# First round of the first feed-forward: its own order on VectorE, and a later wait for the last attention residual on TensorE

## The chip, the cores and the metric

The program runs on one core of one Trainium2 chip. The metric is the device time of one execution in microseconds (us). In the tables of the profile PE is TensorE's matmuls, PEld its weight loads, DVE VectorE, ACT ScalarE, POOL GpSimd. Each engine works through its own instructions in the order in which the program lists them and waits on semaphores for the others.

## The reference

Four blocks are applied one after the other to `x` of 32 x 128 tokens x 128 features in float32, each added to `x`: a cross-attention (two heads, keys from the tokens and from a context of 77 rows), a feed-forward with quantised operands, a second cross-attention, and a second quantised feed-forward. The change lies in the first feed-forward:

```
x = x + _L0_xattn_ref(ctx, layernorm(x), ...)
x = x + _L0_ffn_ref(layernorm(x), w_gate, w_up, w_down)

_act_quant(x): scale = 127 / max(|x| over the features of a token); round(x * scale) / scale
_L0_ffn_ref:   gate = silu(bitlinear(x, w_gate)); up = bitlinear(x, w_up)      (128 -> 512)
               bitlinear(gate * up, w_down)                                    (512 -> 128)
```

`bitlinear` quantises its input by token and uses weights of three values. So a token's 512 hidden values must be complete, and their largest absolute value known, before they can be rounded and multiplied by the down weights.

## The kernel before

The 32 batch items are worked in eight groups of four (`NG = 8`, `GT = 4`); an item is one tile of 128 tokens. The attention is a pipeline over groups, and its last group (7) ends while the first feed-forward's group 0 begins. The order on each engine is written out by hand, one list of calls per engine.

A round `n` of the first feed-forward (`f0_step(n)`, a function of its own on each engine) handles group `n`, tile by tile (j = 0 to 3):

- TensorE `gate_up(n, s, j)`: two products of 512 columns (L735, L736) into banks j % 2 and 2 + j % 2. From tile 2 on it waits for `f0_h_ready`, which says that VectorE has read those banks for the tile two before.
- ScalarE `gate_silu` (L1263), then VectorE `f0_hidden` (L1795), silu times up, into `hid[j]`; `f0_hidden_max` (L1799) is its largest absolute value.
- For a pair of tiles: `f0_hidden_scale` (L1807) and `f0_hidden_inverse` (L1813), which lets ScalarE round the two tiles (`hidden_quantised`, L1271). TensorE transposes them (`tile_transposed`, L753), ScalarE copies both (`hidden_T`, L1280), TensorE multiplies by the down weights (`down`, L764), and VectorE adds the result to `X` (`f0_residual`, L1824).

Group `n + 2` is prepared beside it: GpSimd normalises it (`f0_normalised`, L414 and L417), VectorE takes the largest value of each token (`f0_x_max`, L1770) and its inverse (`f0_x_scale` L1776, `f0_x_inverse` L1781), GpSimd scales and rounds it (`f0_x_integers`, L425 and L428), TensorE transposes it (`x_int_transposed`, L722), ScalarE copies it (`integer_xT`, L1251). There is one buffer `xh` for this, so `f0_x_max(m)` waits for GpSimd and GpSimd's next scaling waits for VectorE's inverse.

The attention's last output projection (`output_projection(z)`, L651, z = 7) goes to bank 6, and `residual(NG - 1)` (L1664) adds it to `X` on VectorE and raises `x_added` to 9. The down products of a round write banks 5 and 6: tile 0 and 2 bank 5, tile 1 and 3 bank 6. TensorE waits for `x_added` 9 in front of all of round 0 (L859), together with the third transposed weight (`wT_copied` 3, L860), which only the down products read.

Of the kernel before, what the change touches and what calls it, by code (L numbers as in the profile page):

```python
# [32 lines left out]
def fused_blocks(nc, A, out):  # L33
# [4 lines left out]
    NG = B // GT  # L38
# [13 lines left out]
    with ctx:  # L52
        signals = {}

        def sig(name):
            if name not in signals:
                signals[name] = ctx.enter_context(nc.semaphore(name))
            return signals[name]
# [194 lines left out]
        def pair_count(n, r):  # L253

            return 2 * n + (r + 1)

        def tile_count(n, j):

            return GT * n + (j + 1)
# [228 lines left out]
        def _(pe):  # L488
# [267 lines left out]
            def down(n, j):  # L756

                r, p = j // 2, j % 2
                pe.wait_ge(sig("f0_hqT_ready"), pair_count(n, r))
                if tile_count(n, j) > 2:  # L760
                    pe.wait_ge(sig("f0_x_added"), tile_count(n, j) - 2)
# [37 lines left out]
            def f0_step(n, s):  # L799

                gate_up(n, s, 2)
                gate_up(n, s, 3)
# [53 lines left out]
            gate_up(0, 0, 1)  # L856
            output_projection(z)
            x_int_transposed(1)
            pe.wait_ge(sig("x_added"), NG + 1)  # L859
            pe.wait_ge(sig("wT_copied"), 3)  # L860
            for n in range(NG - 2):
# [194 lines left out]
        def _(act):  # L1056
# [249 lines left out]
            def f0_step(n, s):  # L1306

                gate_silu(n, s, 2)
                gate_silu(n, s, 3)
# [19 lines left out]
            copy_ot(z)  # L1329
            gate_silu(0, 0, 1)  # L1330
            integer_xT(1, 1)
            for n in range(NG - 2):
# [184 lines left out]
        def _(dve):  # L1517
# [302 lines left out]
            def f0_residual(n, j):  # L1820
# [4 lines left out]
                                       op0=ALU.mult, op1=ALU.add).then_inc(sig("f0_x_added"), 1)  # L1825

            def f0_step(n):

# [5 lines left out]
                f0_hidden(n, 1)  # L1834
                if n == 0:
                    residual(NG - 1)
                if front:
# [4 lines left out]
                f0_hidden_scale(n, 0)  # L1842
                if n >= 1:
                    f0_residual(n - 1, 2)
                f0_hidden_inverse(n, 0)
                if n >= 1:
                    f0_residual(n - 1, 3)
                f0_output_scale(n, 0)
# [10 lines left out]
                f0_output_scale(n, 1)  # L1859
                if n == 0:  # L1860
                    new_moments(NG - 1, 1)
                else:
                    new_moments(n - 1, 2)

# [26 lines left out]
            f0_token_scales(1)  # L1891
            for n in range(NG - 1):
                f0_step(n)
# [324 lines left out]
```

## Time and profile before

| | us |
|---|---|
| median of 3 runs | 462.43 |
| lowest and highest | 459.49, 462.55 |
| the profiled execution, its own time | 463.4 |
| its span | 461.6 |
| VectorE busy | 362.4 |
| TensorE busy | 329.8 |
| ScalarE busy | 306.1 |

The durations below come from the profiled execution. Its own time is 1.8 us longer than its span. Positions such as 186.95 are us from the start of the span. Instructions of one engine overlap by up to 0.1 us in the records (by more on TensorE, whose ends are modelled), so from one start to the next is often a little less than a duration.

### The profile page before, as it was taken

How to read it: one execution, taken by the hardware profiler on the slowest of the kernel's cores; microseconds unless marked ns; L12 is line 12 of the kernel's file. 1: busy time of each engine (PE TensorE's matmuls, PEld its weight loads, DVE VectorE, ACT ScalarE, POOL GpSimd, SP SyncE). 2: the span in 40 equal slices, each digit the busy share in tenths (PEclk: the TensorE clock that was granted, in tenths of full speed). 3: DMA queues.
4: the chain of work that ended last, by engine and by line, in shares of the span. 5: the costliest groups of instructions: out<-in, count | busy, mean ns of one | idle time of the engine just before them, and what ended most of it. 6: DMA issues, size and time to landing. Idle time of an engine off the chain costs nothing.

```text
span 461.6 us, 6417 instructions
## 1 busy us (share of the span) xinstructions
PE 329.8 (71%) x1995; PEld 242.1 (52%) x1995; DVE 362.4 (79%) x917; ACT 306.1 (66%) x536; POOL 118.1 (26%) x147
## 2 busy tenths in 40 slices
PE   0578899999999978566677689986999520000696
PEld 0446778878878967244344367774444100000396
DVE  5868858777877854888987766997587899999964
ACT  1476465675685664588877786798888994694170
POOL 2031298011011333333448349900000001000000
PEclk9999979999999995767765779999999975555799
DMA  6540000000000000000000000000000000000033
GB/s 159 142 135 2 0 1 1 1 1 1 1 1 0 4 0 1 0 2 0 2 1 1 0 2 0 2 2 0 0 1 1 0 0 0 0 1 0 0 92 91
DMA packets 16183, 7.51 MB, mean 16 GB/s; under 512 B 4948, under 2 KB 16022, under 8 KB 16151
## 3 DMA queue, kind: packets, MB, share of 16 engines
q1 hardware_dynamic: 15111, 6.59, 5.5%
q10 hardware_dynamic: 1040, 0.52, 0.4%
q8 instruction: 16, 0.26, 0.2%
q14 instruction: 16, 0.13, 0.1%
HBM read 5.02 MB, written 2.10 MB: 15 GB/s over the span
## 4 chain that ended last, share of the span: by engine, by line
PE 46%; DVE 25%; issue 13%; ACT 12%; POOL 1%; DMA 1%; POOLq 0%; ACTq 0%; DVEq 0%
PE bank L1015 6%; PE bank L1041 5%; PE bank L603 3%; ACT arena L1271 3%; DVE bst L1675 2%; DVE umaxs L2067 2%; DVE arena L2084 2%; PE bank L544 2%; DVE xh L1596 2%; PE bank L635 2%; PE bank L634 2%; PE bank L764 2%; PE bank L890 2%; PE bank L587 2%; PE bank L559 2%
## 5 line engine op out<-in xcount | busy, mean ns | idle before, releaser
L1048 PE MATMUL bank<-wgT,wuT 128*128 128x512 bf16 x16 | 5.0, 482 | 57.2 <-DVE arena L2120 57.2
L1502 ACT ACTIVATE scratch<-arena,magic_cols,scales 128x1536 f32<-128x1536 f32 x14 | 23.0, 1663 | 23.8 <-DVE scales L2022 9.9
L479 POOL PARTITION_ALL_REDUCE amax<-pmax x5 | 3.3, 654 | 131.1 <-DVE pmax L2108 40.1
L1175 ACT ACTIVATE arena<-bank 128x256 f32<-128x256 f32 x32 | 12.3, 384 | 35.8 <-PE bank L620 35.8
L1048 PEld LDWEIGHTS bank<-wgT,wuT 128*128 128x128 bf16 x16 | 1.8, 117 | 60.7 <-issue 59.9
L1263 ACT ACTIVATE arena<-bank,arena 128x512 f32<-128x512 f32 x32 | 21.8, 684 | 15.7 <-PE bank L736 15.5
L753 PE MATMUL bank<-ident,arena 128*128 128x128 f16 x128 | 16.5, 272 | 20.5 <-ACT arena L1271 19.8
L1165 ACT ACTIVATE arena<-bank,arena 128x205 f32<-128x205 f32 x64 | 29.8, 522 | 0.4 <-DVE arena L1635 0.4
L1459 ACT ACTIVATE arena<-bank 128x512 f32<-128x512 f32 x48 | 26.7, 592 | 4.7 <-PE bank L1015 4.7
L603 PE MATMUL bank<-arena 128*128 128x205 f32 x128 | 28.4, 346 | 0.0
L350 POOL TENSOR_TENSOR X<-X,bo_all 128x512 f32<-128x512 f32 x8 | 10.2, 1279 | 71.0 <-DVE xh L1596 64.3
L635 PE MATMUL bank<-arena 77*128 77x65 f32 x128 | 26.2, 288 | 0.0
L1015 PE MATMUL bank<-XT,wu1T 128*128 128x512 f32 x48 | 21.8, 601 | 5.5 <-ACT arena L1459 5.5
L753 PEld LDWEIGHTS bank<-ident,arena 128*128 128x128 f16 x128 | 9.6, 117 | 30.2 <-ACT arena L1271 29.5
L1271 ACT ACTIVATE arena<-scratch,magic_cols,arena 128x512 f16<-128x512 f32 x32 | 24.2, 806 | 1.4 <-DVE arena L1813 1.4
L634 PE MATMUL bank<-arena 128*128 128x65 f32 x128 | 24.7, 277 | 0.0
L1614 DVE TENSOR_SCALAR arena<-bank 128x308 f32<-128x308 f32 (+2 forms) x24 | 10.6, 442 | 17.8 <-PE bank L553 16.3
L603 PEld LDWEIGHTS bank<-arena 128*128 128x128 f32 x128 | 21.3, 191 | 3.4 <-issue 3.3
L1041 PE MATMUL bank<-wd1T,scratch 128*128 128x128 f32 x192 | 22.4, 278 | 0.8 <-DVE scratch L2156 0.8
L1041 PEld LDWEIGHTS bank<-wd1T,scratch 128*128 128x128 f32 x192 | 21.8, 192 | 1.7 <-DVE scratch L2156 1.3
L1795 DVE TENSOR_TENSOR scratch<-arena,bank 128x512 f32<-128x512 f32 x32 | 21.4, 672 | 1.0 <-ACT arena L1263 1.0
L634 PEld LDWEIGHTS bank<-arena 128*128 128x128 f32 x128 | 21.2, 204 | 1.8 <-issue 1.4
(271 smaller groups left out, 1119.9 us busy)
## 6 DMA issues: line engine op xcount, KB each, us to landing
out_x<-X SPq DMA_DIRECT2D x8, 256.0 KB, 2.3
X<-in_x SPq DMA_DIRECT2D x3, 512.0 KB, 5.4
X<-in_x ACTq DMA_DIRECT2D x1, 512.0 KB, 5.5
arena<-in_ctx SPq DMA_DIRECT2D x2, 231.0 KB
arena<-in_ctx SPq DMA_DIRECT2D x1, 462.0 KB
XT<-in_L_ffn_w_gate SPq DMA_DIRECT2D x1, 256.0 KB, 5.3
XT<-in_L_ffn_w_up SPq DMA_DIRECT2D x1, 256.0 KB, 5.2
XT<-in_L_ffn_w_down SPq DMA_DIRECT2D x1, 256.0 KB, 5.3
```

Source lines behind the costliest of these rows:

```text
L603: mm(o[:, h, :], lhsT=qh[s][:, h, j * 128:(j + 1) * 128], rhs=keys[s][:, j, :], start=(h == 0), stop=False)
L634: mm(o, lhsT=PTL[j % 2][:, h, :], rhs=VL[s][:, j, h, :], start=True, stop=False)
L635: last = mm(o, lhsT=PTC[j % 2][:, h, :], rhs=VC[s][:, j, h, :], start=False, stop=True)
L753: last = tp(o[:, (p * F0C + c) * 128:(p * F0C + c + 1) * 128], hq[p][:, c * 128:(c + 1) * 128], ident16[:])
L1015: last = mm(PS[2 + F1C * s + c][:], lhsT=w[:, c * 128:(c + 1) * 128], rhs=XT[:, bass.ds(n * TOK, TOK)], start=True, stop=True)
L1041: last = mm(PS[s][:, j * 128:(j + 1) * 128], lhsT=quant[s][:, c, j * 128:(j + 1) * 128], rhs=wd1T[:, c, :], start=(c == 0), stop=(c == F1C ...
L1165: last = f(P[j % 2][:, h, :], sc[:, h, :], ACT.Exp, bias=nb[:, j, h:h + 1], scale=fq[s][:, j, h:h + 1])
L1263: f(silu[p], PS[p][:], ACT.Silu, scale=token_scales[n % 3][:, 0, j:j + 1]).then_inc(sig("f0_silu_ready"), 1)
L1271: f(hq[p], hid[j], ACT.Identity, bias=magic_cols[:, 0:1], scale=hinv[:, j:j + 1]).then_inc(sig("f0_hq_ready"), 1)
L1459: f(h[:, c, bass.ds(n * TOK, TOK)], PS[2 + F1C * s + c][:], ACT.Copy).then_inc(sig(copied), 1)
L1502: f(tmp[s], GATE[:, :, bass.ds(n * TOK, TOK)], ACT.Identity, bias=MC, scale=scale).then_inc(sig(name), 1)
L1795: v.tensor_tensor(hid[j], silu[p], PS[2 + p][:], ALU.mult).then_inc(sig("f0_h_ready"), 1)
```

## The change

The first round is no longer `f0_step(0)` on VectorE but a list of its own, `f0_first_step`. On TensorE and ScalarE the work for tile 2 of group 0 is taken out of `f0_step(0)` and put ahead of the transposes of group 1's integers and of their copy. TensorE's two waits ahead of the round go to the places that need them: the wait for the third weight to the first down product, the wait for the attention's last residual to the second one, which writes bank 6.

```diff
@@ TensorE, down(n, j)
                 pe.wait_ge(sig("f0_hqT_ready"), pair_count(n, r))
+                if tile_count(n, j) == 1:
+                    pe.wait_ge(sig("wT_copied"), 3)
+                if tile_count(n, j) == 2:
+                    pe.wait_ge(sig("x_added"), NG + 1)
                 if tile_count(n, j) > 2:
                     pe.wait_ge(sig("f0_x_added"), tile_count(n, j) - 2)
@@ TensorE, f0_step(n, s)
-                gate_up(n, s, 2)
+                if n >= 1:
+                    gate_up(n, s, 2)
                 gate_up(n, s, 3)
@@ TensorE, ahead of the rounds
             output_projection(z)
+            gate_up(0, 0, 2)
             x_int_transposed(1)
-            pe.wait_ge(sig("x_added"), NG + 1)
-            pe.wait_ge(sig("wT_copied"), 3)
@@ ScalarE, f0_step(n, s)
-                gate_silu(n, s, 2)
+                if n >= 1:
+                    gate_silu(n, s, 2)
                 gate_silu(n, s, 3)
@@ ScalarE, ahead of the rounds
             gate_silu(0, 0, 1)
+            gate_silu(0, 0, 2)
             integer_xT(1, 1)
@@ VectorE
+            def f0_first_step():
+                f0_hidden(0, 0)
+                f0_hidden_max(0, 0)
+                f0_hidden(0, 1)
+                residual(NG - 1)
+                f0_hidden_max(0, 1)
+                f0_hidden_scale(0, 0)
+                f0_hidden(0, 2)
+                f0_hidden_inverse(0, 0)
+                f0_hidden_max(0, 2)
+                f0_output_scale(0, 0)
+                f0_x_max(2)
+                f0_hidden(0, 3)
+                f0_x_scale(2)
+                f0_hidden_max(0, 3)
+                f0_x_inverse(2)
+                f0_hidden_scale(0, 1)
+                f0_token_scales(2)
+                f0_hidden_inverse(0, 1)
+                f0_residual(0, 0)
+                f0_output_scale(0, 1)
+                f0_residual(0, 1)
+                new_moments(NG - 1, 1)
...
-            for n in range(NG - 1):
+            f0_first_step()
+            for n in range(1, NG - 1):
                 f0_step(n)
```

VectorE's `f0_step` loses its branches for n = 0 and is otherwise as it was. No instruction is added or dropped on any engine.

VectorE, the beginning of round 0, before (L1770 is `f0_x_max`, L1795 `f0_hidden`, L1799 `f0_hidden_max`, L1664 the attention's last residual, L1776 and L1781 the scale and inverse of group 2, L1807 and L1813 those of the first pair's hidden values):

```order
L1795 TENSOR_TENSOR scratch<-arena,bank 128x512 [waits f0_silu_ready]
L1770 TENSOR_REDUCE arena<-xh 128x4 [waits f0_xh_ready]
L1799 TENSOR_REDUCE arena<-scratch 128x1 [waits f0_h_ready]
L1795 TENSOR_TENSOR scratch<-arena,bank 128x512 [waits f0_silu_ready]
L1664 TENSOR_TENSOR X<-X,bank 128x512 [waits xb_ready,y_ready]
L1776 TENSOR_SCALAR arena<-arena 128x8 [waits f0_scale_step]
L1799 TENSOR_REDUCE arena<-scratch 128x1 [waits f0_h_ready]
L1781 RECIPROCAL arena<-arena 128x4 [waits f0_scale_step]
L1807 SCALAR_TENSOR_TENSOR arena<-arena 128x2 [waits f0_hmax_ready,f0_ag_ready]
L1813 RECIPROCAL arena<-arena 128x2 [waits f0_hscale_step]
```

The same place in the changed program, where VectorE's lines are numbered six higher (L1801 is `f0_hidden`, L1805 its maximum, L1670 the residual, L1776 now `f0_x_max`):

```order
L1801 TENSOR_TENSOR scratch<-arena,bank 128x512 [waits f0_silu_ready]
L1805 TENSOR_REDUCE arena<-scratch 128x1 [waits f0_h_ready]
L1801 TENSOR_TENSOR scratch<-arena,bank 128x512 [waits f0_silu_ready]
L1670 TENSOR_TENSOR X<-X,bank 128x512 [waits xb_ready,y_ready]
L1805 TENSOR_REDUCE arena<-scratch 128x1 [waits f0_h_ready]
L1813 SCALAR_TENSOR_TENSOR arena<-arena 128x2 [waits f0_hmax_ready,f0_ag_ready]
L1801 TENSOR_TENSOR scratch<-arena,bank 128x512 [waits f0_silu_ready]
L1819 RECIPROCAL arena<-arena 128x2 [waits f0_hscale_step]
L1805 TENSOR_REDUCE arena<-scratch 128x1 [waits f0_h_ready]
L1823 TENSOR_TENSOR arena<-arena 128x2
L1776 TENSOR_REDUCE arena<-xh 128x4 [waits f0_xh_ready]
L1801 TENSOR_TENSOR scratch<-arena,bank 128x512 [waits f0_silu_ready]
```

The wait for GpSimd's group 2 (`f0_xh_ready`) stood second in the round and stands now behind the hidden values of three tiles and the first pair's scale and inverse.

TensorE from the attention's last projection to the first pair's transposes, before:

```order
L651 MATMUL bank<-woT,arena 128x128 [waits q_scaled,ot_copied]
L651 MATMUL bank<-woT,arena 128x128 x3
L722 MATMUL bank<-ident,arena 128x128 [waits f0_xqT_ready,f0_xq_ready]
L722 MATMUL bank<-ident,arena 128x128 x3
L735 MATMUL bank<-wgT,arena 128x512 [waits f0_h_ready,wT_copied,x_added]
L736 MATMUL bank<-wuT,arena 128x512
L735 MATMUL bank<-wgT,arena 128x512 [waits f0_h_ready]
L736 MATMUL bank<-wuT,arena 128x512
```

And in the changed program:

```order
L651 MATMUL bank<-woT,arena 128x128 [waits q_scaled,ot_copied]
L651 MATMUL bank<-woT,arena 128x128 x3
L735 MATMUL bank<-wgT,arena 128x512 [waits f0_h_ready]
L736 MATMUL bank<-wuT,arena 128x512
L722 MATMUL bank<-ident,arena 128x128 [waits f0_xqT_ready,f0_xq_ready]
L722 MATMUL bank<-ident,arena 128x128 x3
L735 MATMUL bank<-wgT,arena 128x512 [waits f0_h_ready]
L736 MATMUL bank<-wuT,arena 128x512
```

Tile 2's two products stand ahead of the four transposes of group 1's integers and wait for `f0_h_ready` alone.

## Rows read from the trace of the kernel before

**Rows 1.** The page: its span, and each engine's busy time.
```profile
span 461.6 us, 6417 instructions
PE 329.8 (71%) x1995; PEld 242.1 (52%) x1995; DVE 362.4 (79%) x917; ACT 306.1 (66%) x536; POOL 118.1 (26%) x147
```

**Rows 2.** Waits, 178 to 187 us: who waited for whom, total, times, longest.
```profile
PE bank L735 <- DVE X L1664: 3.8, 1, 3.8
```

**Rows 3.** Chain of waits into round 0: start, us, what.
```profile
183.35 1.05 POOL xh L417
...
186.29 0.61 DVE X L1664
...
186.95 0.61 PE bank L735
```

**Rows 4.** VectorE in order of time: start, duration, line; idle before and releaser in brackets.
```profile
179.97 0.68 DVE L1795 TENSOR_TENSOR scratch<-arena,bank 128x512 f32<-128x512 f32 x1
184.42 0.69 DVE L1770 TENSOR_REDUCE arena<-xh 128x4 f32<-128x512 f32 x1 [3.77 <-POOL xh L417]
...
193.48 0.35 DVE L1824 SCALAR_TENSOR_TENSOR X<-bank,arena,X 128x128 f32<-128x128 f32 x1 [1.28 <-PE bank L764]
...
195.44 0.65 DVE L1795 TENSOR_TENSOR scratch<-arena,bank 128x512 f32<-128x512 f32 x1
196.01 0.68 DVE L1770 TENSOR_REDUCE arena<-xh 128x4 f32<-128x512 f32 x1
```

**Rows 5.** TensorE in order of time, around the last output projection.
```profile
180.23 0.63 PE L736 MATMUL bank<-wuT,arena 128*128 128x512 bf16 x1
...
180.70 2.07 PE L651 MATMUL bank<-woT,arena 128*128 128x128 f32 x8
182.56 0.63 PE L722 MATMUL bank<-ident,arena 128*128 128x128 f16 x4
```

**Rows 6.** ScalarE in order of time, round 0.
```profile
180.90 0.69 ACT L1263 ACTIVATE arena<-bank,arena 128x512 f32<-128x512 f32 x1 [0.26 <-PE bank L736]
183.24 0.69 ACT L1251 ACTIVATE arena<-bank,magic_cols 128x512 bf16<-128x512 f16 x1 [1.65 <-PE bank L722]
...
189.46 1.51 ACT L1271 ACTIVATE arena<-scratch,magic_cols,arena 128x512 f16<-128x512 f32 x2
```

**Rows 7.** GpSimd in order of time: group 2's scaling to group 3's normalised values.
```profile
187.79 1.04 POOL L425 TENSOR_TENSOR xh<-xh,arena 128x512 f32<-128x512 f32 x1 [3.40 <-DVE arena L1781]
...
191.15 1.04 POOL L417 TENSOR_TENSOR xh<-xh,rstd 128x512 f32<-128x512 f32 x1
...
198.82 1.04 POOL L425 TENSOR_TENSOR xh<-xh,arena 128x512 f32<-128x512 f32 x1 [6.64 <-DVE arena L1781]
```

**Rows 8.** Windows of 1 us: length; PE, PEld, DVE, ACT, POOL busy; PEclk; DMA.
```profile
186.00:187.00 1.00, 0.05 (x1) 0.05 (x2) 1.00 (x4) 0.00 (x0) 0.00 (x0) 0.99 0.00 0
187.00:188.00 1.00, 1.00 (x3) 0.38 (x4) 0.95 (x5) 0.00 (x0) 0.21 (x1) 0.50 0.00 0
...
199.00:200.00 1.00, 0.88 (x12) 0.70 (x11) 0.31 (x2) 0.82 (x5) 0.92 (x2) 1.00 0.06 16
...
201.00:202.00 1.00, 0.75 (x6) 0.49 (x7) 1.00 (x2) 0.80 (x2) 0.94 (x1) 0.50 0.00 0
```

**Rows 9.** Chain of waits: transposes and down products at either clock.
```profile
191.02 0.62 PE bank L753 x4
...
192.84 0.62 PE bank L764 x4
...
213.38 0.41 PE bank L753 x4
...
214.99 0.41 PE bank L764 x4
```

**Rows 10.** Windows behind the last round, columns as in group 8.
```profile
268.00:276.00 8.00, 6.72 (x42) 4.92 (x42) 4.50 (x20) 7.39 (x11) 2.48 (x5) 0.57 0.00 0
278.00:303.00 25.00, 23.44 (x177) 20.30 (x176) 20.55 (x63) 18.52 (x43) 20.56 (x21) 1.00 0.00 1
```

More of the change, by code:

```diff
@@ L1834, in f0_step @@
                 f0_hidden(n, 1)
-                if n == 0:
-                    residual(NG - 1)
                 if front:
@@ L1842, in f0_step @@
                 f0_hidden_scale(n, 0)
-                if n >= 1:
-                    f0_residual(n - 1, 2)
+                f0_residual(n - 1, 2)
                 f0_hidden_inverse(n, 0)
-                if n >= 1:
-                    f0_residual(n - 1, 3)
+                f0_residual(n - 1, 3)
                 f0_output_scale(n, 0)
@@ L1859, in f0_step @@
                 f0_output_scale(n, 1)
[L1860 to L1863, printed above, removed]
+                new_moments(n - 1, 2)
             z = NG - 1
```

## The prediction

> **What bounds the kernel now.** I read the page first: no engine is full, VectorE at 362 of 461.6 us is the busiest [rows 1], so what the change is worth depends on which wait ends last where it acts. The view of waits around the start of the first feed-forward shows one large entry: tile 2's gate product on TensorE waits 3.8 us for the attention's last residual on VectorE [rows 2]. The chain of waits tells why: it runs from GpSimd's normalisation of group 2 (183.35 + 1.05 = 184.40) over VectorE to the residual at 186.29 and to TensorE at 186.95 [rows 3]. The order of time on VectorE closes it. VectorE has the first hidden tile done at 179.97 + 0.68 = 180.65 and then stands 3.77 us before `f0_x_max(2)`, whose data GpSimd delivers only at 184.40 [rows 4]. Everything queued behind it waits too: the first maximum, the residual, whose projection ended at 180.70 + 2.07 = 182.77 [rows 5], and tile 1's hidden values, whose silu was done at 180.90 + 0.69 = 181.59 [rows 6]. So the chain lies on a wait that its own work does not need.
>
> **The change, part by part.** I follow each step to the first pair's rounding on ScalarE, which began at 189.46 [rows 6].
>
> 1. VectorE's order. The first maximum goes ahead at 180.7 (0.68 long, as all its 512-column steps [rows 4]), tile 1's hidden values at 181.65, the residual at 182.8, when its projection ends. It now stands behind a wait for TensorE, but a short one. Tile 1's maximum follows at 183.4, the first scale at 184.1.
>
> 2. TensorE. Tile 2's products need `f0_h_ready` 1 (180.65) and nothing of the residual, so they start right behind the projection, where the transposes L722 started, at 182.56 [rows 5]. From one 512-column product to the next is 0.47 us (180.23 to 180.70), and the second takes 0.63: they end at 182.56 + 0.47 + 0.63 = 183.7. The four transposes of group 1 come behind them, some 0.45 us later than before, then tile 3's products, which need tile 1's hidden values (182.3): about 183.5 + 0.45 + 0.47 + 0.63 = 185.0.
>
> 3. ScalarE. Silu of tile 2 from 183.7 to 184.4, the copy of group 1 (0.69 [rows 6]) to 185.0, silu of tile 3 to 185.7, and the rounding right behind it at 185.6, since an instruction starts about 0.1 before the end of the one ahead. Its inverse is ready: VectorE takes tile 2's hidden values at 184.4, as soon as their silu is done, and the inverse comes behind them at 185.0 to 185.2. So the rounding starts at 185.6, not 189.46: **3.9 us earlier**. That is more than the 3.8 of the wait alone because one silu moves ahead of the stall as well. The view of waits could not give more than that by itself, and the ScalarE order caps it.
>
> 4. What is late next. The transposes, copy and down products follow ScalarE's rounding with unchanged lengths, so the first feed-forward residual, 193.48 before [rows 4], comes at 189.6. The moved wait for `x_added` sits behind the second down product's other needs, and the residual is done at 183.5: nearly six us of margin, cost nothing. If that cover went, all the down products of the round would queue behind it. `wT_copied` 3 costs nothing for the same reason: the third weight was copied before the round began.
>
> 5. GpSimd. `f0_x_max(2)` is no longer at 184.42 but behind tile 2's maximum, from 185.1 to 185.8; it ends at 186.4, tile 3's hidden values at 187.1 and maximum at 187.8, so the inverse of group 2 ends near 188.0, just behind the 187.79 at which GpSimd took it up before [rows 7]. GpSimd needs from the scaling at 187.79 to the end of group 3's normalisation at 191.15 + 1.04 = 192.19 [rows 7], 4.4 us, so group 3 is now ready near 192.4. VectorE, 3.9 us early, wants it for `f0_x_max(3)` at 196.01 - 3.9 = 192.1 [rows 4]. It waits 0.3 us, with tile 0's maximum and tile 1 of round 1 queued behind. **Loss 0.3 us.** From the next round on GpSimd idles 6.64 us before its scaling [rows 7] and cannot be late. The integers of group 2 are ready at 188.0 + 2.2 = 190.2, and TensorE comes to transpose them behind the down products (189.6) and two products of 512 columns, near 190.5: no loss, but hardly a margin. Here I could be wrong by some tenths.
>
> 6. ScalarE's and TensorE's lists are otherwise the same; no DMA is touched, SyncE's stores wait for groups at the very end.
>
> Waits alone: 3.9 - 0.3 = 3.6 us. All later stages follow by semaphores, nothing is tied to absolute time, so I see nothing that gives it back.
>
> **The clock.** The granted clock fell to 0.50 of full, 1.2 GHz, right where TensorE resumed after its wait: it was 0.99 of full, 2.4 GHz, from 186 to 187 and 0.50 from 187 to 188. With the gap of 3.8 us reduced to about 1.4 (185.0 to 186.4) it may stay up. But it also fell after 200, behind a microsecond with TensorE 0.88 busy, to 0.50 by 201 [rows 8], so a short gap is no guarantee. On the chain of round 0 lie four transposes and four down products between rounding and first residual: 0.62 each at the lower clock, 0.41 at the upper [rows 9], together 0.42 us. I bound the effect on this round by 0 and +0.4 and take 0.2, half, since the rows show both behaviours. The Trainium skill, "TensorE: Matmul & The Clock Gate", § Part 1, says that the throttled state is the default and that activity releases it. By that rule the removed stall would leave the clock up and round 0 would give the whole 0.4, a little more than I count; the fall after 200 speaks against taking it as certain.
>
> **Sum.** 3.6 + 0.2 = 3.8 us. The profiled execution's own 463.4 would become 459.6; it lies 1.0 above the median of the runs, 462.43, so the median becomes **458.6 us**. That is 0.8% faster. A measurement of this kernel can tell about 1% (4.6 us) from no change.
>
> **Rivals.**
>
> - *The clock pays more than a round.* For: all rounds run with the clock going up and down, and behind the last round the clock was at 0.57 for 8 us while TensorE was busy 6.72 of them, before 25 us at full [rows 10]. A shift of 4 us can move where it rises. If half of those 6.7 us of work ran at twice the rate, 1.7 us more would go; with the whole 0.42 of round 0 the gain is 3.6 + 0.4 + 1.7 = 5.7, giving 456.7. This is the direction in which that rule of the Trainium skill points. Against: round starts are set by VectorE and ScalarE as well, which don't speed up. Chance 0.24.
> - *Part of the gain is taken back* by a queue: group 2's integers late at TensorE, or ScalarE, where tile 2's silu now stands ahead of the copy of group 1. Should the inverse of group 2 slip by one more 0.68 step and its wait be paid in rounds 0 and 1, with the copy's 0.69, 2 x 0.68 + 0.69 = 2.0 us go: 460.6. Chance 0.13. That the change does nothing (462.4), since the gap was covered by other work, I give 0.04: the chain lies on it, and ScalarE idles there as well, 1.65 us before 183.24 [rows 6].
> - *The clock turns against it, slower than before.* Place: the second attention from 278 to 303, where TensorE is busy 23.44 of 25 us, all at 1.00 [rows 10]. Price: work done at half rate takes twice as long, so each us of present work at 0.50 costs 1 us. It decides once 3.8 us of that work fall into the lower clock (then it is level); for over 1% slower, 8.4 us. With the lower clock through 10 us of work: 462.4 - 3.8 + 10 = 468.6. Against: TensorE is fed densely there by the same waits as before, whatever the shift. Chance 0.05.
> - My forecast, waits gone and the clock nearly as before: 0.54, its own range 457.6 to 460.
>
> **Chances and range.** Faster by over 1% (below 457.8): 0.24 of the clock rival, and 0.05 of the forecast's own tail: 0.29. Slower by over 1%: 0.05. Within 1%: 0.66. The range, 455.8 to 461.2, takes in the clock rival's 456.7 with a us to spare below and the partly lost gain above; the runs before alone span 3 us.
>
> **What would show it.** In the changed profile VectorE should have no gap of over 1.3 us between the first hidden tile and tile 3's; TensorE should have tile 2's products right behind the output projection at about 182.6 and no wait on the residual. The first rounding should start near 185.6, the first down residual near 189.6, `f0_x_max(3)` near 192.4 with a wait of a few tenths for GpSimd. GpSimd's scaling of group 3 should come 3.6 earlier than the 198.82 before [rows 7], at 195.2. Wrong if the rounding is early but that is not (then the loss is in GpSimd or in the integers' transposes), or if both are early and the end is not (then look at the clock from 268 on).

## The result, and the profile after

The changed kernel took 460.61 us, the median of 20 runs (452.46 to 462.78), and the kernel before 463.32 in 20 runs on the same chips (459.3 to 465.91): 2.7 us, 0.6% faster. The forecast was 458.6 from a median of 462.43, so a gain of 3.8. The means, 459.77 and 462.93, differ by 3.2 with a standard error of 0.8. The ratio of runs is 0.9872 [0.9825, 0.992]; it is taken from the runs near each kernel's fastest, of which the changed kernel has only 6 of 20, and so it shows more than the medians. The profiled execution took 461.74 us (463.4 before), with a span of 459.9 (461.6 before).

The first view is that of waits around the start of the first feed-forward, the same stretch as [rows 2], of the changed kernel. Columns: total, times, longest.

```profile
PE bank L753 <- ACT arena L1275: 3.3, 2, 2.9
...
ACT arena L1275 <- DVE arena L1819: 0.9, 1, 0.9
```

TensorE's wait of 3.8 us for the residual is gone. What it waits for now is the rounding itself (L753 <- L1275). ScalarE waits 0.9 us for an inverse of VectorE, which the forecast did not have. VectorE in order of time, the changed kernel, to be held against [rows 4]:

```profile
180.55 0.68 DVE L1801 TENSOR_TENSOR scratch<-arena,bank 128x512 f32<-128x512 f32 x1
181.26 0.69 DVE L1805 TENSOR_REDUCE arena<-scratch 128x1 f32<-128x512 f32 x1
182.13 0.69 DVE L1801 TENSOR_TENSOR scratch<-arena,bank 128x512 f32<-128x512 f32 x1 [0.18 <-ACT arena L1267]
182.73 0.68 DVE L1670 TENSOR_TENSOR X<-X,bank 128x512 f32<-128x512 f32 x1
183.33 0.68 DVE L1805 TENSOR_REDUCE arena<-scratch 128x1 f32<-128x512 f32 x1
184.11 0.87 DVE L1813 SCALAR_TENSOR_TENSOR arena<-arena 128x2 f32<-128x2 f32 x1
...
185.50 0.15 DVE L1819 RECIPROCAL arena<-arena 128x2 f32<-128x2 f32 x1
...
186.28 0.68 DVE L1776 TENSOR_REDUCE arena<-xh 128x4 f32<-128x512 f32 x1
...
189.52 0.35 DVE L1830 SCALAR_TENSOR_TENSOR X<-bank,arena,X 128x128 f32<-128x128 f32 x1 [0.77 <-PE bank L768]
...
192.94 0.69 DVE L1776 TENSOR_REDUCE arena<-xh 128x4 f32<-128x512 f32 x1 [0.23 <-POOL xh L417]
...
194.13 0.68 DVE L1801 TENSOR_TENSOR scratch<-arena,bank 128x512 f32<-128x512 f32 x1
```

The first hidden tile is followed by its maximum with no gap, the residual (L1670) starts at 182.73, where 182.8 was forecast, and `f0_x_max(2)` comes at 186.28 without any wait. `f0_x_max(3)` waits 0.23 us for GpSimd; 0.3 was forecast. One row is out of line: the scale L1813 works on 128 x 2 numbers and takes 0.87 us, where the reciprocal on as many takes 0.15. The row 194.13 is tile 1 of round 1. ScalarE, against [rows 6]:

```profile
182.91 0.69 ACT L1267 ACTIVATE arena<-bank,arena 128x512 f32<-128x512 f32 x1 [0.81 <-PE bank L736]
...
185.69 1.52 ACT L1275 ACTIVATE arena<-scratch,magic_cols,arena 128x512 f16<-128x512 f32 x2 [0.94 <-DVE arena L1819]
...
197.60 0.28 ACT L1291 ACTIVATE arena<-bank 128x128 f32<-128x128 f32 x1 [0.97 <-PE bank L782]
```

The rounding began at 185.69, where 185.6 was forecast. ScalarE stood 0.94 us ahead of it, though, waiting for the inverse, whose own chain is the long L1813. The last row belongs to round 1: a copy of what TensorE's fold left in its bank, 0.97 us after ScalarE had nothing else to do. The fold is the short products in float32 (L777 to L782) that prepare the next attention's weights.

TensorE, to be held against [rows 5], shows two things that the forecast did not have:

```profile
181.28 1.16 PE L651 MATMUL bank<-woT,arena 128*128 128x128 f32 x8
...
186.56 0.40 PE L753 MATMUL bank<-ident,arena 128*128 128x128 f16 x4 [2.95 <-ACT arena L1275]
...
188.87 1.03 PE L768 MATMUL bank<-wdT,arena 128*128 128x128 bf16 x8 [0.78 <-ACT arena L1284]
```

The output projection took 1.16 us in place of 2.07: the granted clock rose to full 0.61 us behind the first hidden tile here, and 3.59 us behind it in the kernel before, ahead of anything that the change touches. And TensorE, done early, stood 2.95 us before the first transposes, where 1.4 was forecast.

Absolute times hide something here: the part ahead of the first feed-forward, which the change does not touch, ended 0.58 us later in this execution (the first hidden tile at 180.55, 179.97 before). So I compare starts **from VectorE's first hidden tile of round 0 on**, each kernel's start less that one, in us:

| start of | before | after | gain |
|---|---|---|---|
| rounding of round 0 | 9.49 | 5.14 | 4.35 |
| round 1 (its first hidden tile) | 15.47 | 11.50 | 3.97 |
| round 2 | 26.49 | 23.96 | 2.53 |
| round 5 | 59.36 | 56.72 | 2.64 |
| round 7 | 81.74 | 77.55 | 4.19 |
| last moments of the first feed-forward (L1675, now L1681) | 138.24 | 133.55 | 4.69 |
| first gate product of the second (L1015, now L1019) | 144.80 | 141.16 | 3.64 |
| last instruction of VectorE | 278.17 | 275.93 | 2.24 |

The gain is there, 1.4 us of it go in round 1, come back in rounds 5 and 6, and 2.4 us go in the stretch behind the last moments. 2.24 less the 0.58 of the late entry is the 1.7 us between the spans. Both losses stand beside a lower clock. Windows of the changed kernel (length; PE, PEld, DVE, ACT, POOL busy; PEclk; DMA):

```profile
187.00:197.00 10.00, 7.27 (x39) 4.23 (x40) 7.72 (x26) 6.95 (x10) 5.32 (x6) 0.55 0.01 2
197.00:208.00 11.00, 8.24 (x46) 5.06 (x48) 9.38 (x30) 8.17 (x15) 3.10 (x4) 0.50 0.00 1
318.00:324.00 6.00, 5.22 (x12) 2.50 (x11) 2.06 (x7) 3.03 (x5) 0.41 (x1) 0.50 0.00 0
```

And the same of the kernel before, the last a stretch with the same work:

```profile
187.00:197.00 10.00, 6.50 (x38) 3.13 (x38) 8.49 (x26) 7.10 (x11) 4.16 (x4) 0.66 0.00 0
...
197.00:208.00 11.00, 7.54 (x52) 4.59 (x51) 9.68 (x31) 8.72 (x17) 4.16 (x4) 0.67 0.01 2
322.00:328.00 6.00, 4.75 (x17) 2.39 (x16) 2.17 (x7) 4.45 (x7) 0.41 (x1) 1.00 0.00 0
```

In round 1 (192.05 to 204.51) the granted clock was 0.50 of full, 1.2 GHz, where it was 0.74 on average in round 1 of the kernel before (195.44 to 206.46). At the head of the second feed-forward it was 0.50 in place of 1.00. What that costs there stands in the chain of waits of the changed kernel (start, us, what):

```profile
319.55 1.09 PE bank L955 x4
320.64 1.28 PE bank L1007 x3
321.92 27.12 PE bank L1019 x60
```

and of the kernel before:

```profile
323.66 0.63 PE bank L951 x4
324.28 0.65 PE bank L1003 x3
324.93 25.76 PE bank L1015 x60
```

0.46 + 0.63 + 1.36 = 2.45 us for the same instructions. The fall is at about 317.7, just after TensorE had waited 2.18 us (314.6 to 316.8). The kernel before has the same wait, and its clock stayed up. TensorE in the changed kernel, then in the one before:

```profile
316.78 0.66 PE L955 MATMUL bank<-ident,scratch 128*128 128x128 f32 x4 [2.18 <-ACT scratch L1390]
```

```profile
320.89 0.66 PE L951 MATMUL bank<-ident,scratch 128*128 128x128 f32 x4 [2.18 <-ACT scratch L1384]
```

So the wait is no sufficient cause, and the loss need not be the change's.

### The profile page after: what moved, and what is told of

Same layout as the page of the kernel before. It is cut to its first block, busy times and chain, and to the rows that moved or that the text cites. A ratio compares the mean times of both kernels' runs of the same rounds, so it can differ in the third digit from the quotient of the medians.

```text
span 459.9 us, 6409 instructions
## 1 busy us (share of the span) xinstructions
PE 327.6 (71%) x1986; PEld 239.9 (52%) x1995; DVE 363.2 (79%) x917; ACT 305.9 (67%) x536; POOL 118.0 (26%) x147
## 4 chain that ended last, share of the span: by engine, by line
PE 46%; DVE 31%; ACT 13%; issue 7%; POOL 1%; DMA 1%; ACTq 0%; DVEq 0%; POOLq 0%
PE bank L1019 6%; PE bank L1045 5%; PE bank L603 3%; DVE bst L1681 2%; DVE umaxs L2092 2%; DVE arena L2145 2%; DVE arena L2109 2%; PE bank L544 2%; DVE xh L1602 2%; PE bank L635 2%; DVE scratch L1801 2%; PE bank L634 2%; DVE omaxs L2092 2%; ACT arena L1275 2%; PE bank L559 2%
## 5 line engine op out<-in xcount | busy, mean ns | idle before, releaser
L1052 PE MATMUL bank<-wgT,wuT 128*128 128x512 bf16 x15 | 6.0, 583 | 57.6 <-DVE arena L2145 57.6
L753 PE MATMUL bank<-ident,arena 128*128 128x128 f16 x128 | 15.7, 262 | 22.0 <-ACT arena L1275 21.4
L350 POOL TENSOR_TENSOR X<-X,bo_all 128x512 f32<-128x512 f32 x8 | 10.2, 1278 | 71.4 <-DVE xh L1602 64.5
L1019 PE MATMUL bank<-XT,wu1T 128*128 128x512 f32 x48 | 21.8, 601 | 5.5 <-ACT arena L1465 5.5
L753 PEld LDWEIGHTS bank<-ident,arena 128*128 128x128 f16 x128 | 9.2, 114 | 31.4 <-ACT arena L1275 30.7
L1275 ACT ACTIVATE arena<-scratch,magic_cols,arena 128x512 f16<-128x512 f32 x32 | 24.2, 804 | 1.9 <-DVE arena L1819 1.8
L603 PEld LDWEIGHTS bank<-arena 128*128 128x128 f32 x128 | 21.3, 191 | 3.4 <-issue 3.3
L1801 DVE TENSOR_TENSOR scratch<-arena,bank 128x512 f32<-128x512 f32 x32 | 21.4, 672 | 1.4 <-ACT arena L1267 1.4
L1019 PE MATMUL bank<-XT,wg1T 128*128 128x512 f32 x48 | 22.2, 624 | 0.0
L1805 DVE TENSOR_REDUCE arena<-scratch 128x1 f32<-128x512 f32 x32 | 21.8, 683 | 0.4
```

The source lines that it names most:

```text
L603: mm(o[:, h, :], lhsT=qh[s][:, h, j * 128:(j + 1) * 128], rhs=keys[s][:, j, :], start=(h == 0), stop=False)
L753: last = tp(o[:, (p * F0C + c) * 128:(p * F0C + c + 1) * 128], hq[p][:, c * 128:(c + 1) * 128], ident16[:])
L1019: last = mm(PS[2 + F1C * s + c][:], lhsT=w[:, c * 128:(c + 1) * 128], rhs=XT[:, bass.ds(n * TOK, TOK)], start=True, stop=True)
L1275: f(hq[p], hid[j], ACT.Identity, bias=magic_cols[:, 0:1], scale=hinv[:, j:j + 1]).then_inc(sig("f0_hq_ready"), 1)
L1801: v.tensor_tensor(hid[j], silu[p], PS[2 + p][:], ALU.mult).then_inc(sig("f0_h_ready"), 1)
```

## The experiments

Theory V: all of the gain comes from VectorE's new order, and TensorE's and ScalarE's new lists are worth nothing beside it. Its rival: tile 2's early products are needed too. For what is lost behind, theory C has TensorE's clock take it, and its rival a queue that the change moves (GpSimd's, or the integers'). In what follows "at +5.1" means 5.1 us after VectorE's first hidden tile. Each experiment's median stands beside one of the kernel before from the same chip; the changed kernel itself was timed only in the runs of the section above, so comparisons of an experiment's time with it go across chips.

**VectorE's new order alone.** The changed kernel, with TensorE and ScalarE as before.

```diff
-                if tile_count(n, j) == 1:
-                    pe.wait_ge(sig("wT_copied"), 3)
-                if tile_count(n, j) == 2:
-                    pe.wait_ge(sig("x_added"), NG + 1)
...
-            gate_up(0, 0, 2)
             x_int_transposed(1)
+            pe.wait_ge(sig("x_added"), NG + 1)
+            pe.wait_ge(sig("wT_copied"), 3)
```

> VectorE's list for round 0 as in the change, TensorE and ScalarE as before (tile 2 behind group 1's transposes, wait for the attention's last residual ahead of the round). Times are from VectorE's first hidden tile of round 0 (before: first rounding on ScalarE at +9.49, the change: +5.14). Theory V (the stall was VectorE's own place in line before GpSimd's group 2, so the order of VectorE pays): the residual is done at +2.9, tile 2's products follow, tile 3's silu ends near +4.9, the inverse is there at +5.1, so the rounding starts at +5.2 to +5.5 and the time is within 0.5 us of the change's. Theory P (TensorE's wait for the residual is what costs): the wait still stands ahead of the round, most of the gain is gone, rounding later than +8.

Measured: 459.95 us (before 463.85), ratio 0.9908 [0.9866, 0.9951]. Its TensorE and ScalarE rows:

```profile
183.71 0.39 PE L735 MATMUL bank<-wgT,arena 128*128 128x512 bf16 x1 [0.35 <-DVE X L1664]
```

```profile
185.87 1.52 ACT L1271 ACTIVATE arena<-scratch,magic_cols,arena 128x512 f16<-128x512 f32 x2 [0.25 <-DVE arena L1813]
```

Tile 2's product still waits for the residual, but 0.35 us, not 3.8. The rounding is at +5.15 (the change 5.14), and all later starts agree with the change's within 0.15 us. Theory V holds to the tenth: the rest of the change moves nothing that ends last here. It does give ScalarE room. In this kernel ScalarE waits only 0.25 us for the inverse, in the change 0.94. So with an earlier inverse the lists could count for up to 0.7 us, an estimate from these two waits; no run has VectorE's order alone with an early inverse.

**TensorE's and ScalarE's new lists alone.** VectorE as before; the opposite half of the edit. Two cuts of the difference to the changed kernel:

```diff
-            def f0_first_step():
...
+                if n == 0:
+                    residual(NG - 1)
```

> TensorE and ScalarE as in the change (tile 2 ahead, wait for the residual at the second down product), VectorE's list as before. Theory V: VectorE still stands before GpSimd's group 2 until +4.4, tile 1's hidden values come at +5.65, the first pair's inverse at +7.9; silu of tiles 2 and 3 is no longer behind the residual, so the rounding starts at +8.1 instead of +9.49 and about 1.4 us are gained. Theory P: rounding near +5.5, 3.5 us or more gained.

Measured: 460.25 us in 6 runs that spread over 456.06 to 466.0, ratio 0.9877 [0.983, 0.9925]. Time alone can't decide with such a spread; the position can. The rounding came at +8.10, 1.4 earlier than before, and waits as before. VectorE and ScalarE:

```profile
185.87 0.69 DVE L1776 TENSOR_REDUCE arena<-xh 128x4 f32<-128x512 f32 x1 [3.77 <-POOL xh L417]
```

```profile
189.51 0.81 ACT L1275 ACTIVATE arena<-scratch,magic_cols,arena 128x512 f16<-128x512 f32 x1 [0.38 <-DVE arena L1819]
```

The gap of 3.77 us of [rows 4] is unchanged: TensorE no longer waits for it, but ScalarE does, through the inverse. The lists are worth 1.4 us at the rounding alone, and nothing there beside VectorE's order, as the run above shows.

**One line moved in the kernel before.** Only `f0_x_max(2)` goes behind the residual.

```diff
                 f0_hidden(n, 0)
-                if front:
+                if front and n >= 1:
                     f0_x_max(n + 2)
...
                     residual(NG - 1)
+                    f0_x_max(n + 2)
```

> The kernel before with one line moved: in round 0 VectorE takes group 2's maximum behind the attention's last residual instead of second. Theory V (the place of that wait is the cause): tile 1's hidden values come at +1.6 and the residual at +2.9, VectorE then stands to +4.45 for GpSimd, and the first rounding starts at +6.5 (before +9.49, the change +5.14): 3.0 of the change's 4.35 us with one line, about 460 us by the same clock. Rival (tile 2 behind the residual, or the later wait on TensorE, carries the gain): rounding at +8 or later.

Measured: 460.87 us (before 463.72), ratio 0.9842 [0.978, 0.9903]; rounding at +6.43. VectorE still waits at the moved instruction, but has its urgent work behind it:

```profile
185.01 0.69 DVE L1770 TENSOR_REDUCE arena<-xh 128x4 f32<-128x512 f32 x1 [1.51 <-POOL xh L417]
```

One line gives 3.1 of the 4.35 us at the rounding and 2.85 us of median against its own runs of before, which can't be told from the 2.7 of the whole change.

**GpSimd held back.** The changed kernel; group 2's normalisation waits until the first hidden scale is done. It tests why a scale of 128 x 2 numbers took 0.87 us: theory S, that a GpSimd instruction beside it holds it, against a cause on VectorE alone.

```diff
                 pool.wait_ge(sig("x_centred"), m + 1)
+                if m == 2:
+                    pool.wait_ge(sig("f0_hscale_step"), 1)
```

> The change, and GpSimd starts the second half of group 2's normalisation only when VectorE's first scale of hidden values (128 x 2, one instruction) is done. In the change that instruction took 0.87 us and ended 0.01 us after GpSimd's instruction that ran beside it; elsewhere it takes 0.16. Theory S (VectorE's instructions with two operands in SBUF, started while a GpSimd instruction runs, end only with it): it takes 0.16 to 0.2 here, tile 2's hidden values start 0.6 earlier, the rounding at +4.5 instead of +5.14, and group 2's maximum is not late. Rival W (it waits for the result of the maximum ahead of it): it takes 0.87 again and the rounding stays at +5.1.

Measured: one run, 460.44 us; rounding at +4.29 in place of 5.14. VectorE, then GpSimd:

```profile
183.55 0.16 DVE L1815 SCALAR_TENSOR_TENSOR arena<-arena 128x2 f32<-128x2 f32 x1
...
188.51 0.90 DVE L1825 TENSOR_TENSOR arena<-arena 128x2 f32<-128x2 f32 x1
```

```profile
183.85 1.04 POOL L419 TENSOR_TENSOR xh<-xh,rstd 128x512 f32<-128x512 f32 x1 [0.44 <-DVE arena L1815]
...
188.35 1.04 POOL L430 TENSOR_TENSOR arena<-xh,magic_cols 128x512 f16<-128x512 f32 x1
```

With GpSimd out of the way the scale takes 0.16 us and the rounding starts 0.85 earlier: 0.71 are the scale's, and the scale itself started 0.13 earlier (+3.43, the change +3.56), in an execution whose clock rose at +0.35 in place of +0.61. Further on, where GpSimd is not held, L1825 starts 0.16 into a GpSimd instruction and ends at 189.41, 0.02 after that one's 189.39. Theory S holds. Executions without the edit bear it out: where the clock was up earlier and the scale started 0.09 us ahead of the GpSimd instruction (+3.29 against +3.38), in the filled change and in the single run further down, it took 0.16 us and the rounding came at +4.16. So holding GpSimd back pays only where the scale would come late.

**Products that fill TensorE's waits, in the changed kernel and in the one before.** Ahead of each pair's transposes TensorE does 4 or 3 products whose result is not used, and ahead of the second feed-forward 13 and 8 in place of 4 and 4. They stand where TensorE waits anyway.

```diff
+            def round_filler(n, r):
+                if pair_count(n, r) > 1:
+                    pe.wait_ge(sig("f0_hqT_ready"), pair_count(n, r) - 1)
+                else:
+                    pe.wait_ge(sig("wT_copied"), 3)
+                for i in range(4 if r == 0 else 3):
+                    mm(PS[4][:], lhsT=wuT[:, 0:128], rhs=wgT[:], start=True, stop=True)
...
-                    for i in range(4):
+                    for i in range((4, 13, 8)[n - NG]):
```

> The change, with TensorE products that nobody reads put into its waits: 3 or 4 of 512 columns (into bank 4, before it is written) ahead of each pair's transposes in rounds 0 to 5, and 9 and 4 more than the present 4 in the two waits before the last transposes ahead of the second feed-forward. Theory C (what varies between executions, and what the change's profiled execution lost behind 318 us, is TensorE's granted clock falling in such waits): the clock stays at 1.00 through the rounds and at the first gate product of the second feed-forward, a round takes 10.3 to 10.6 us instead of 10.7 to 12.5, the first gate product comes 3 us earlier and the whole is 452 to 456 us, with a narrower spread. Rival Q (the clock only follows; what is lost is lost in queues): rounds stay at 11 us, the fillers delay the transposes behind them, and the time is that of the change or 1 to 3 us more.

> The kernel before with the same unread products in the same waits. Theory C: it gains as much by them as the change does, 4 to 6 us, so that the difference between the two filled kernels is the change's own: 4.0 to 4.4 us at the first rounding, and as much at the end. Rival Q: no gain from the fillers, the two filled kernels differ by 2 to 3 us as the unfilled ones do.

Measured: the changed kernel with them 454.29 us (453.18 to 455.19; ratio 0.979 [0.9763, 0.9818]), the kernel before with them 456.65 (454.06 to 458.18; 0.9836 [0.98, 0.9872]); before itself 463.85. More work on TensorE takes 7.2 us off the kernel before. Whether it narrows the spread is open: the standard deviation of the changed kernel's runs goes from 3.0 us to 0.7, but that of the kernel before only from 1.9 to 1.7, and the last kernel below, with the same products, has 2.6. One window of 55 us in the changed kernel filled:

```profile
208.00:263.00 55.00, 36.11 (x277) 19.23 (x277) 50.37 (x159) 45.71 (x64) 30.37 (x40) 0.95 0.00 1
```

and of the kernel before, filled:

```profile
208.00:263.00 55.00, 36.87 (x287) 20.08 (x287) 49.90 (x154) 44.64 (x65) 30.66 (x38) 0.97 0.00 1
```

The same window without the products, the changed kernel and the one before:

```profile
208.00:263.00 55.00, 33.91 (x238) 19.37 (x240) 47.34 (x147) 43.63 (x64) 29.04 (x37) 0.81 0.00 1
```

```profile
208.00:263.00 55.00, 38.15 (x233) 21.70 (x230) 45.50 (x147) 42.31 (x61) 28.75 (x36) 0.69 0.00 1
```

The clock is at 0.95 and 0.97 over 55 us in place of 0.81 and 0.69, and rounds 2 to 5 take 10.3 us each on average in both filled kernels, where they took 10.8 and 11.0. Of the 5.5 us by which the filled kernel before is ahead at its end, 5.0 are gained by the start of round 7. That the clock takes time from the rounds (theory C) is shown; round 1 of the filled change is an exception. Between the two filled kernels 4.0 to 4.4 us were expected; it is 2.4 by the medians and 3.3 at VectorE's last instruction (+269.35 and +272.65). That is a miss. The lead is 5.6 us at the start of round 1 (+9.57 and +15.16) and 3.2 at that of round 2 (+22.99 and +26.19), so the loss lies in round 1 of the filled change: 13.42 us. Its VectorE and TensorE:

```profile
191.06 0.69 DVE L1787 TENSOR_REDUCE arena<-xh 128x4 f32<-128x512 f32 x1 [1.19 <-POOL xh L417]
```

```profile
192.98 0.61 PE L735 MATMUL bank<-wgT,arena 128*128 128x512 bf16 x1 [1.93 <-DVE scratch L1812]
```

Now that round 0 is fast, group 3 comes 1.19 us late for `f0_x_max(3)`, tile 1 of round 1 is queued behind it, TensorE waits 1.93 us for that, and with the clock down again the fold's products follow. The four added products take 1.91 us there, and ScalarE then waits 1.01 us for the transposes behind them, where it waits 0.70 without (the change, at 200.73): once the clock is down, the added products stand in the way. The rival, GpSimd's queue, is thus worth 0.23 us in the change and over 1 us once the rest is faster.

**Only the products ahead of the second feed-forward**, in the changed kernel.

```diff
-                    for i in range(4):
+                    for i in range((4, 13, 8)[n - NG]):
```

> The change with unread products only in the two waits before the last transposes ahead of the second feed-forward (9 and 4 more), none in the rounds. Theory C: the clock is up at the first gate product in every execution, which comes 1.0 us earlier than in the change's trace by the last moments (7.6 us behind them, now 6.5), the 60 products take 25.8 instead of 27.1 us; the time is 2.4 us lower, 457 to 458 median, still spread over 5 us by the rounds. Rival Q: no change, 460.6.

Measured: 458.04 us (before 463.72), ratio 0.9867 [0.9827, 0.9908]. Its chain:

```profile
318.32 0.63 PE bank L955 x4
318.95 0.65 PE bank L1007 x3
```

The chain is at the durations of the kernel before. The median is 5.7 us below the kernel before, where the change's was 2.7 below: 3.0 more, with 2.4 expected. The time does not settle it alone, as it goes across chips, and this kernel's profile was already 2.1 us ahead of the change's where the first added product ran. All profiled executions fall into two kinds here: from the last moments to the first gate product 6.56 us and from there to VectorE's last instruction 133.4, or 7.61 and 134.8, each within 0.05. The slower kind costs 2.45 us more. To it belong the change, VectorE's order alone, the two lists alone, and the timed kernel below; to the faster one the kernel before, the one with one line moved, that with GpSimd held, the single run below, and all four kernels with the added products. The two below are the same kernel, in both kinds. So what was lost at this place in the change's profile is real in that execution, but it goes by the execution, and is not shown to be the change's doing.

**`f0_x_max(3)` behind tile 1's hidden values.** The changed kernel, against the loss in round 1; first one run, then six.

```diff
-                if front:
+                if front and n != 1:
                     f0_x_max(n + 2)
                 f0_hidden_max(n, 0)
                 f0_hidden(n, 1)
+                if front and n == 1:
+                    f0_x_max(n + 2)
```

> The change, and in round 1 VectorE takes group 3's maximum behind tile 1's hidden values instead of second. Theory G (as predicted, GpSimd's group 3 is late for it by some tenths, 0.23 in the change's trace, with round 1 queued behind): tile 1's hidden values in round 1 come at +12.8 instead of +13.58, 0.6 for the maximum itself and 0.2 for the wait; if the clock is no better, the fold's products still take 1.9 us and round 2 starts at +23.2 instead of +23.96. Rival: the wait was covered, round 2 starts at +23.9 all the same.

> The kernel of e6 again, timed. In e6's single execution the first hidden tile came at 173.76, six us earlier than in any other here, because the clock was up from 60 to 66 us and again from 173 on, ahead of anything this edit touches; that part is luck. Theory G: what is its own is round 1 in 11.5 us instead of the change's 12.46, so the median of many executions lies 0.8 to 1.2 us below the change's 460.6, at 459.5. Rival: the 449.4 was the edit's, the median is under 455.

Measured: one run of 449.36 us, then 458.03 in 6 runs (before 464.53), ratio 0.9861 [0.9764, 0.9958]; 459.5 was expected. Round 1 took 11.50 and 11.55 us, where the change took 12.46. In both, tile 1 comes 1.29 us after the round's start, where it took 2.07 in the change: 0.8 us from the order on VectorE itself, 0.8 expected. The clock did not give that, as tile 1's silu had been done long before in all three. Behind tile 1 the round takes 10.2 and 10.3 us, 10.4 in the change, with the clock at full for the first 2.2 us of either round and at 0.50 for the rest. The two medians, 458.03 here and the change's 460.61, are from different chips, and the ratio's interval is too wide to show 0.9 us. The 449.36 must not be read as a gain: its first hidden tile was at 173.76, 6.8 us before the change's, ahead of anything that the edit touches. One stretch of that work, with that kernel and then the change:

```profile
60.00:66.00 6.00, 6.00 (x34) 4.37 (x32) 4.77 (x11) 4.96 (x12) 6.00 (x8) 1.00 0.01 3
```

```profile
60.00:66.00 6.00, 6.00 (x19) 4.09 (x18) 1.13 (x3) 2.44 (x6) 6.00 (x8) 0.57 0.01 3
```

TensorE is busy throughout in both and finishes 34 products in one and 19 in the other, at a clock of 1.00 and 0.57. A single time of this kernel says nothing at the level of a per cent.

**All together.** The filled change, with GpSimd held for group 2, `f0_x_max(3)` later, and the second output scale ahead of the first residual.

```diff
-                f0_residual(0, 0)
                 f0_output_scale(0, 1)
+                f0_residual(0, 0)
                 f0_residual(0, 1)
```

> The change with the unread products of e3, group 3's maximum behind tile 1's hidden values in round 1 (e6), GpSimd held for one instruction (e7) and the second pair's output scale ahead of the first residual. In e3 round 1 took 13.4 us, since VectorE stood 1.19 us for GpSimd's group 3, TensorE then 1.9 us, and the clock fell for the fold's products. Theory C with G: that wait is gone, the clock stays up, round 1 takes 11.0, and the time is e3's 454.3 less 2.0 to 2.5: 452. Rival Q: TensorE meets another wait in round 1 and the clock falls all the same: 454.

Measured: 451.77 us in 6 runs (446.18 to 453.0; before 464.53), ratio 0.9733 [0.9658, 0.9808]; 452 was expected. This version beats both kernels. The profiled execution is the fastest of the six. Rounding at +4.16, round 1 10.11 us, where 11.0 was expected. Holding GpSimd gave nothing at the rounding, which the filled change had at +4.16 as well; what each of the other edits gives can't be read from this run. A window from the end of its round 0 into round 1:

```profile
180.00:192.00 12.00, 8.42 (x72) 4.78 (x72) 11.31 (x36) 10.52 (x18) 8.33 (x8) 1.00 0.00 1
```

VectorE is busy 11.31 of 12 us there, so this stretch is now at VectorE's own work.

## Why the prediction was right, and where not

1. *The chain through `f0_x_max(2)`*: right. Moving that line alone brings the rounding 3.1 us forward, and TensorE's wait for the residual is gone.
2. *The rounding 3.9 us earlier, capped by ScalarE*: right in size, 4.35 from the first hidden tile on, but not by the steps that I gave. Counted from the first hidden tile I had the rounding at +5.63 (185.6 - 179.97), and it came at +5.14; that 185.69 looks like 185.6 is the late entry of 0.58 us and chance. ScalarE's order was no cap in this execution: tile 2's silu was done at 182.91 + 0.69 = 183.60, which is +3.05, where I had +4.43. TensorE had run ahead of my times because its clock rose earlier. ScalarE then waited 0.94 us for the inverse, which the scale L1813 (0.87 us beside GpSimd) held back. With the clock as low as in the kernel before, the forecast's own steps come true. The timed kernel with `f0_x_max(3)` later has the change's round 0, its clock rose only at +3.51, and its ScalarE rows are

```profile
179.43 0.69 ACT L1267 ACTIVATE arena<-bank,arena 128x512 f32<-128x512 f32 x1 [2.06 <-PE bank L736]
...
181.16 1.52 ACT L1275 ACTIVATE arena<-scratch,magic_cols,arena 128x512 f16<-128x512 f32 x2
```

   with the first hidden tile at 175.75: tile 2's silu done at +4.37, and the rounding at +5.41 right behind ScalarE's own work, with no wait. So the rounding of one and the same round 0 lies at +5.41, +5.14 or +4.16 by how early the clock is up. In the kernel before it lies at +9.49 at the low clock and at +9.50 in the filled one, where the clock was up: the stall hides the difference. The gain at the rounding is 4.1 to 5.3 us.
3. *First down residual 3.9 earlier*: 189.52 - 180.55 = 8.97 against 193.48 - 179.97 = 13.51, 4.5 earlier. *`f0_x_max(3)` waits 0.3 for GpSimd*: 0.23. Tile 1 of round 1 gains 3.65 (194.13 - 180.55 = 13.58 against 17.23), where waits alone were to give 3.6. That is no luck: it is GpSimd's group 3 that sets this point, so the 0.45 us that the rounding gained beyond the forecast do not reach it. *GpSimd's scaling of group 3, 3.6 earlier*: 195.76 - 180.55 = 15.21 against 198.82 - 179.97 = 18.85, 3.64. *The moved wait for `x_added` costs nothing*: no wait on the residual appears.
4. *The clock, 0 to +0.4 in round 0, taken at +0.2, and nothing later*: from the rounding to the first residual the gain grew from 4.35 to 4.54, so the +0.2 is there; the transposes ran at the upper clock (0.40) and the down products at the lower (1.03 for eight). "Nothing later" is what was mis-sized. In the profiled execution the gain shrank by 1.4 us in round 1, beside a clock of 0.50 and the 0.23 us for GpSimd, grew by 1.7 to round 7, and shrank by 2.45 ahead of and in the second feed-forward. The forecast named 268 onwards as the place to look if the early parts came true and the end did not, and there it was, though in the second feed-forward (318), not in the second attention, where the rival had it. One reading of the rows left out what counts as well. The fall after 200 was put behind a microsecond with TensorE 0.88 busy, and taken as a sign that a short gap is no guarantee, but TensorE did nothing in the microsecond of the fall (TensorE busy 0.00, clock 0.82):

```profile
200.00:201.00 1.00, 0.00 (x0) 0.00 (x0) 1.00 (x5) 1.00 (x5) 0.98 (x1) 0.82 0.00 0
```

   The fall came inside an idle stretch of 1.28 us (199.87 to 201.15). The rule of the Trainium skill, "TensorE: Matmul & The Clock Gate", § Part 1, that activity releases the clock points the right way: with the added products the clock was 0.95 and 0.97 over 55 us, in place of 0.81 and 0.69.
5. *The sum*: 3.6 by waits was measured to 0.1 us where it was to be seen. The end got 2.7 by the medians and 3.2 by the means, 0.6 to 1.1 less than forecast. No run shows what takes those. They are smaller than the clock's scatter in one execution, 2.45 us at a single place, so that the total came near 3.8 is in part luck.

What stays open: whether the new order makes the fall at 318 more frequent. The same kernel showed it and did not, and one or two profiles of each can't tell.

## What to carry to other kernels

In an engine's list, an instruction that waits for data of the next stage belongs behind everything that this stage's chain needs; look for it where the chain of waits runs through an engine that itself stood idle, and try the one line before rewriting the order. Compare two traces from a common event onwards, not by absolute time, or a late entry and a clock's fall elsewhere will pass for the change's work; and ask of each position at which clock its execution was, since the same round 0 had its rounding anywhere from +4.16 to +5.41. Where TensorE waits a microsecond or two in every round and isn't the bound, see what the granted clock does there: products without a use were worth 7.2 of 464 us here, more than twice the 2.7 of the reordering.

## What the hardware showed beside

**VectorE held by GpSimd.** L1813 in the change started at 184.11 and ended at 184.98; the GpSimd instruction beside it (128 x 512, two tiles from SBUF) ran from 183.93 to 184.97. The same scale took 0.16 us when GpSimd was held. Rows of VectorE from the kernel before, beside [rows 7]'s scaling from 187.79 to 188.83 and the integers' step from 188.91 to 189.95:

```profile
187.94 0.90 DVE L1817 TENSOR_TENSOR arena<-arena 128x2 f32<-128x2 f32 x1
...
189.37 0.61 DVE L1786 TENSOR_TENSOR arena<-arena,scale_consts 128x12 f32<-128x12 f32 x1
189.90 0.67 DVE L1799 TENSOR_REDUCE arena<-scratch 128x1 f32<-128x512 f32 x1
```

Both small ones end within 0.03 us after GpSimd's (188.84 and 189.98), while the maximum, with one operand, and the hidden tiles, with one operand from PSUM (0.67), take their usual time beside the same GpSimd work. The Trainium skill, "SBUF — State Buffer", § Who interferes with whom, states that a VectorE instruction with two SBUF inputs contends with a GpSimd instruction that reads SBUF, since its second input comes through an interface they share. Beside GpSimd's tensor_tensor instructions on 128 x 512 numbers the traces agree. From 178 to 270 us of all twelve profiles, 126 steps of VectorE on 128 x 2 or 128 x 12 numbers, with two inputs from SBUF, started inside such an instruction, 0.26 us or more before its end. Of these 123 ended within 0.05 us of its end, and the other three had started within 0.04 us of its start. Beside GpSimd's tensor_tensor instructions on 128 x 4 numbers, which take their inputs from SBUF too, no hold is seen in any of 21 cases: in the kernel before, the step below started 0.18 us into one that ran from 223.17 to 224.23.

```profile
223.35 0.16 DVE L1786 TENSOR_TENSOR arena<-arena,scale_consts 128x12 f32<-128x12 f32 x1
```

The cost is up to 0.75 us for an instruction of 0.15, which is why small scale steps are worth keeping out of a GpSimd pass when they lie on the chain.

**The clock and the scatter.** The same kernel's runs differ by 10 us (452.46 to 462.78), and the parts ahead of the first feed-forward, which no edit touches, by up to 7.7 us between the profiled executions (first hidden tile at 173.76 to 181.45). Falls of the clock to 0.50 stand beside the differences that the profiles show here; that they make up all of the scatter of the runs is not shown. With TensorE's waits filled, six runs lay within 2.0 us (the change), 4.1 (the kernel before) and 6.8 (all together). Waits of 2.18 us were followed by a fall in some executions and not in others.
